# Macaron block with a selective scan on one core: another order for the mixer's first steps, and sequences that begin from a constant zero

## Chip, cores and metric

The kernel runs on one core of a Trainium2 chip. The metric is device time in microseconds (us) of one launch. The kernel before took 5300.96 us (median of 3 runs, 5300.76 to 5301.46). PE is TensorE, DVE is VectorE, ACT is ScalarE, POOL is GpSimd, SP is the engine whose queue issues every DMA here.

## The reference, cut to what matters

Input x is (4, 2048, 512) in fp32: four sequences of 2048 tokens. Three phases follow one another:

```python
x = x + 0.5 * ffn(layernorm(x))        # phase f1
x = x + mixer(layernorm(x))            # phase mx
x = x + 0.5 * ffn(layernorm(x))        # phase f2
```

The mixer, with 1024 inner channels and 16 states for each channel:

```python
x_in = inp - mean(inp); x, z = split(x_in @ W_in)
x = silu(conv1d(x, conv_w, padding=(1, 2)) + conv_b)      # 4 taps
B, C = split(x @ W_x)                                      # 16 each
delta = softplus(x @ W_dt + b_dt)
h[t] = exp(delta[t] * A) * h[t-1] + delta[t] * B[t] * x[t] # h = 0 before t = 0 of each sequence
y = sum_s(h[t, s] * C[t, s]) + x * D
out = (y * silu(z)) @ W_out + inp
```

## The kernel before, in words

Each phase is a block of its own with one hand-ordered instruction stream for each engine, tied together by semaphores; at a phase's end all engines meet. Phase f1 works through 16 chunks of 512 tokens. For its last chunk (`left == 1`) it also centres the mixer's weights W_in (`centre`, DVE L470, with means from PE L651), makes the second layer norm twice, once as `h2` for the mixer's input (`second_norm`, ACT L340) and once as x + norm(x), stored as `xs` for the mixer's residual (`add_second_norm`, ACT L346, after the copies of the transposed `h2`, L354). SP stores `xs` (L218) when that is done, then the transposed `h2` (L227).

Phase mx cuts each sequence into 8 chunks of 256 tokens, 32 chunks in all, numbered i. A chunk has 32 steps n (`NU`): 8 blocks b of 128 channels times 4 groups g of 4 states. One step:

- ACT: four exponentials exp(delta * A) into PSUM banks `ps_da` (L1145), two for each half step.
- POOL: `times_b` (L948) multiplies B with delta*u into `dbu`, for two steps in one instruction (128x2048), ahead of the scans by at most the four buffers `NM`.
- DVE: four scans (L1231, `tensor_tensor_scan`, 128x256), each started from `hst`, the state that the previous chunk left, one number for each partition. Then a product with C for the half whose states stand in PSUM (`hc`, L1243, four buffers `NC`).
- POOL multiplies the other half with C (L961), PE adds all up with an identity matrix (L1384 and L1394), DVE adds the last ones and gates (L1210, L1217).
- ACT keeps the last column of every scan in `hst` (`keep` L1075, `keep_psum` L1093).

Beside the scans of chunk i, the work of chunk i+1 is done at fixed steps, given by tables of due times (`IN_AT`, `GATE_AT`, `DT_AT`, `BC_AT`, ...): PE's input product (L1322), ACT's first conv tap (L1001), DVE's three other taps (L1202, once every four steps), PE's gate product (L1333), PE's delta product (L1351) with ACT's abs, relu, exp and log behind it (L1060 to L1069), PE's B and C product (L1342), which ACT copies (`copy_bc`, L1053) and SP stores and spreads again over the partitions (`spread`, L850). A gate product of block b waits for the taps of block b of the chunk after (`s_cq`), since both use the same two PSUM banks `ps_m`.

For chunk 0 there is no chunk before it. Its own preparation, and what of chunk 1 is due before step 0, is unrolled in each engine's `prologue`, which goes through the due times n from -41 to -1 and issues what is due.

At the start of each of the four sequences DVE's `sequence(b)` waits until ACT has kept every state of the sequence before (`s_st`, `s_kd`) and clears `hst` with a memset (L1259); the scans then wait for it (`s_rst`). The chunks of sequences 1 and 2 lie in one hardware loop, those of 0 and 3 are unrolled around it.

Of the kernel before, what the change touches and what calls it, by code (L numbers as in the profile page):

```python
# [16 lines left out]
ALU = mybir.AluOpType  # L17
# [32 lines left out]
def ffn_phase(nc, name, x_in, w_r, w_k, w_v, mu_r, mu_k, out, ahead, hT_pad=None):  # L50
# [8 lines left out]
    with ExitStack() as ctx:  # L59
# [220 lines left out]
        def _(act):  # L280
# [91 lines left out]
            def body(b, c, i, left):  # L372
# [27 lines left out]
        def _(dve):  # L400
# [102 lines left out]
            def body(b, c, i, left):  # L503
# [180 lines left out]
def mixer_phase(nc, hT_pad, xs_in, ahead, w_dt, w_out, w_k, mu_r, mu_k, bc_dram, out):  # L684
# [8 lines left out]
    with ExitStack() as ctx:  # L693
# [75 lines left out]
        s_rst = sem("state_zeroed")  # L769
# [52 lines left out]
        def over_chunks(eng, prologue, body, sequence=None, epilogue=None):  # L822
# [3 lines left out]
            if sequence:  # L826
                sequence(0)
            for c in range(MC):
                body(c, c % 2)
            with eng.Fori(1, BATCH - 1) as b:  # L830
                if sequence:
                    sequence(b)
                for c in range(MC):
                    body(MC * b + c, c % 2)
            if sequence:
                sequence(BATCH - 1)
            for c in range(MC):
                body(MC * (BATCH - 1) + c, c % 2)
# [4 lines left out]
        def _(sp):  # L843
# [82 lines left out]
        def _(pool):  # L926
# [11 lines left out]
            def times_b(i, n):  # L938

                b, g = divmod(n, NG)  # L940
                if b == 0:
                    pool.wait_ge(s_bl[g], 16 * (i + 1))
                    pool.wait_ge(s_bl[g + 1], 16 * (i + 1))
# [30 lines left out]
            def body(i, par):  # L974
                for n in range(NU):
                    if n % 2 == 0:
                        times_b(i, n)
# [12 lines left out]
            over_chunks(pool, prologue, body, None, epilogue)  # L990

        @block.scalar
        def _(act):
# [107 lines left out]
            def prologue():  # L1101
                act.wait_ge(s_wv, 16 * 6)
                A.preload_act_table_set("silu_and_others")
                for n in range(EARLIEST, 0):
                    for b, c in due_before(IN_AT, n, TAPS):
                        first_tap(c, c, b)
                    if n == DT_AT[0] + RELU:
                        A.preload_act_table_set("natural_log_exp_and_others")
                    for b, c in due_before(DT_AT, n, RELU):
                        relu(c, b)  # L1110
                    for b, c in due_before(GATE_AT, n, ZCOPY):
# [3 lines left out]
                    for b, c in due_before(BC_AT, n, COPY):  # L1115
                        copy_bc(c)
                    for b, c in due_before(DT_AT, n, EXP):
                        exp_neg(c, b)
                    for b, c in due_before(DT_AT, n, LOG):
                        log(c, b)  # L1120
# [413 lines left out]
```

## Time and profile before

| | |
|---|---|
| runs | 5300.76, 5300.96, 5301.46 us |
| profiled execution | 5301.37 us, span 5299.6 us |
| busy in the span | PE 97%, DVE 91%, POOL 76%, ACT 72% |
| phase f1 | 0 to 672 us |
| phase mx | 672 to 4687 us, first scan at 718.12 us |
| phase f2 | 4687 us to the end |

Busy shares are means over three phases with different work; the mixer takes 76% of the span. A row of the timeline gives start, length, engine, line and operation, output and inputs, shapes, how many merged, and in brackets the idle time before and what ended it. "x8" after a matmul of L1333 stands for four products, each recorded twice.

### The profile page before, as it was taken

The numbers are of one execution on the slowest core, as the hardware profiler recorded it, in microseconds if no ns is written. First come the engines' busy times: TensorE is split into PE (matmuls) and PEld (weight loads), VectorE is DVE, ScalarE is ACT, GpSimd is POOL, SyncE is SP. The second block draws the span as 40 slices with busy tenths as digits, with TensorE's granted clock in tenths as the row PEclk, the third lists the DMA queues.
The fourth block names the chain that finished last, engine by engine and source line by source line (L and its number), as shares of the span: only waits on it lengthen the run. The fifth ranks groups of instructions, "written<-read, shape, count | busy, mean of one in ns | idle before, by whom it ended". The sixth has DMA issues, their size and how long they took to land. (4 is left out here: it accounts for less than half of the span.)

```text
span 5299.6 us, 78283 instructions
## 1 busy us (share of the span) xinstructions
PE 5149.5 (97%) x22400; PEld 4133.8 (78%) x22400; DVE 4797.7 (91%) x8052; ACT 3822.1 (72%) x9596; POOL 4033.1 (76%) x1700
## 2 busy tenths in 40 slices
PE   8999989999999999999999999999999999979999
PEld 6777767778777877778777878777777778758887
DVE  6777679999999999999999999999999999966775
ACT  4656568878877888787778878877888887744443
POOL 1111069999999999999999999999999999931110
PEclk9999999999999999999999999999999999989999
DMA  2222231111111111111111111111111111111111
GB/s 82 89 78 82 97 108 45 45 45 53 56 54 48 45 45 45 45 45 45 49 50 49 45 47 55 54 55 45 45 45 45 45 45 45 65 52 56 63 51 45
DMA packets 137340, 291.31 MB, mean 55 GB/s; under 512 B 23280, under 2 KB 40688, under 8 KB 136944
## 3 DMA queue, kind: packets, MB, share of 16 engines
q1 hardware_dynamic: 136944, 286.75, 16.2%
q8 instruction: 161, 2.64, 0.2%
q14 instruction: 235, 1.93, 0.1%
HBM read 218.53 MB, written 68.18 MB: 54 GB/s over the span
## 5 line engine op out<-in xcount | busy, mean ns | idle before, releaser
L948 POOL TENSOR_TENSOR mx_dbu<-mx_bs,mx_du 128x2048 f32<-128x2048 f32 x512 | 2320.1, 4531 | 101.8 <-DVE mx_hp L1231 74.7
L1145 ACT ACTIVATE mx_ps_da<-mx_dl,mx_a 128x256 f32<-128x256 f32 x4096 | 1776.0, 465 | 58.3 <-DVE mx_hp L1231 23.8
L1231 DVE TENSOR_TENSOR_SCAN mx_hp<-mx_ps_da,mx_hst,mx_dbu 128x256 f32<-128x256 f32 x2048 | 1503.1, 734 | 11.1 <-ACT mx_ps_da L1145 8.1
L1231 DVE TENSOR_TENSOR_SCAN mx_ps_da<-mx_ps_da,mx_hst,mx_dbu 128x256 f32<-128x256 f32 x2048 | 1416.9, 738 | 16.3 <-POOL mx_dbu L948 6.9
L961 POOL TENSOR_TENSOR mx_hp<-mx_hp,mx_cs 128x1024 f32<-128x1024 f32 (+1 forms) x576 | 1218.1, 2120 | 2.7 <-ACT mx_hst L1075 2.7
L1384 PE MATMUL mx_ps_y<-mx_hc,mx_ident 128*128 128x256 f32 x4096 | 1054.7, 380 | 2.9 <-ACT mx_ps_y L1014 2.8
L1351 PE MATMUL mx_ps_m<-mx_u,mx_w_dt 128*128 128x256 f32 x4096 | 925.9, 379 | 1.3 <-issue 1.3
L1384 PEld LDWEIGHTS mx_ps_y<-mx_hc,mx_ident 128*128 128x128 f32 x4096 | 779.6, 190 | 111.4 <-ACT mx_ps_y L1014 4.5
L1351 PEld LDWEIGHTS mx_ps_m<-mx_u,mx_w_dt 128*128 128x128 f32 x4096 | 778.1, 190 | 107.5 <-issue 1.7
L1394 PE MATMUL mx_ps_y<-mx_hp,mx_ident 128*128 128x256 f32 x3072 | 837.0, 381 | 15.6 <-POOL mx_hp L961 15.6
L1394 PEld LDWEIGHTS mx_ps_y<-mx_hp,mx_ident 128*128 128x128 f32 x3072 | 580.5, 190 | 183.0 <-issue 88.1
L1243 DVE TENSOR_TENSOR mx_hc<-mx_ps_da,mx_cs 128x512 f32<-128x512 f32 x1024 | 681.9, 666 | 1.1 <-PE mx_ps_y L1384 1.0
L1093 ACT ACTIVATE mx_hst<-mx_ps_da 128x2 f32<-128x2 f32 x1022 | 171.0, 167 | 647.9 <-DVE mx_hc L1243 645.2
L246 POOL TENSOR_TENSOR f_rstd<-f_ve,f_half 128x4 f32<-128x4 f32 x48 | 48.4, 1008 | 704.7 <-DVE f_ve L414 704.6
L1333 PE MATMUL mx_ps_m<-mx_hT,mx_w_in 128*128 128x256 f32 x2048 | 501.4, 387 | 56.3 <-DVE mx_u L1202 55.8
L1333 PEld LDWEIGHTS mx_ps_m<-mx_hT,mx_w_in 128*128 128x128 f32 x2048 | 380.1, 190 | 154.1 <-DVE mx_u L1202 104.9
L1322 PE MATMUL mx_ps_m<-mx_hT,mx_w_in 128*128 128x259 f32 x2048 | 493.2, 383 | 7.2 <-PEq L59 5.2
L1322 PEld LDWEIGHTS mx_ps_m<-mx_hT,mx_w_in 128*128 128x128 f32 x2048 | 390.1, 191 | 107.2 <-issue 48.9
L1361 PE MATMUL mx_ps_c<-mx_w_out,mx_gy 128*128 128x512 f32 x992 | 466.1, 592 | 0.0
L1202 DVE SCALAR_TENSOR_TENSOR mx_u<-mx_ps_m,mx_cw,mx_u 128x256 f32<-128x256 f32 x768 | 365.7, 476 | 48.6 <-ACT mx_u L1001 30.3
L252 POOL TENSOR_TENSOR mx_w_in<-f_xhT 128x2048 f32<-128x2048 f32 x30 | 108.5, 3616 | 317.1 <-ACT f_xhT L302 317.1
L1361 PEld LDWEIGHTS mx_ps_c<-mx_w_out,mx_gy 128*128 128x128 f32 x992 | 188.5, 190 | 131.4 <-issue 118.6
(120 smaller groups left out, 7005.5 us busy)
## 6 DMA issues: line engine op xcount, KB each, us to landing
mx_bs<-bc_scratch SPq DMA_DIRECT2D x128, 512.0 KB, 4.6
mx_cs<-bc_scratch SPq DMA_DIRECT2D x128, 512.0 KB, 3.8
mx_hT<-hT_scratch SPq DMA_DIRECT2D x32, 518.0 KB, 4.1
hT_scratch<-f_h2T SPq DMA_DIRECT2D x16, 1024.0 KB, 8.5
mx_xo<-xs_scratch SPq DMA_DIRECT2D x32, 512.0 KB, 3.6
x_scratch<-mx_xo SPq DMA_DIRECT2D x32, 512.0 KB, 2.9
f_x<-in_L_attn_inp SPq DMA_DIRECT2D x12, 1024.0 KB, 6.4
xs_scratch<-f_x SPq DMA_DIRECT2D x12, 1024.0 KB, 4.4
```

The costliest lines, as they stand in the source:

```text
L948: G.tensor_tensor(dbu[:, n % NM:n % NM + 2].rearrange("p n s t -> p (n s) t"), bs[:, g:g + 2].rearrange("p n s t -> p (n s) t"), bcast(du[ ...
L961: G.tensor_tensor(h, h, cs[:, g:g + k, SD:SG, :], ALU.mult).then_inc(s_pr, k)
L1145: ins = A.activation(ps_da[DA_BANK[p]][:, k, :], dl[:, b % NL, :], ACT.Exp, scale=a_sb[:, b, s:s + 1])
L1202: V.scalar_tensor_tensor(out=q, in0=in_bank(b)[:, step:step + T], scalar=cw[:, step, b:b + 1], in1=q, op0=ALU.mult, op1=ALU.add).then_inc( ...
L1231: ins = V.tensor_tensor_scan(da if half == 0 else hp[:, n % NH, k, :], da, dbu[:, n % NM, s, :], hst[:, b, SG * g + s:SG * g + s + 1], ALU ...
L1243: V.tensor_tensor(hc[:, n % NC, :, :], ps_da[DA_BANK[2 * n]][:, :, :], cs[:, g, 0:SD, :], ALU.mult).then_inc(s_m2, 1)
L1322: ins = M.matmul(in_bank(b)[:, 0:TH], w_in_sb[:, f, b * P:(b + 1) * P], hT[cp][:, f, :], start=(f == 0), stop=(f == NB - 1))
L1333: ins = M.matmul(m_bank(b)[:, 0:T], w_in_sb[:, f, DI + b * P:DI + (b + 1) * P], hT[cp][:, f, PAD_L:PAD_L + T], start=(f == 0), stop=(f == ...
L1351: ins = M.matmul(m_bank(b)[:, 0:T], w_dt_sb[:, k, b * P:(b + 1) * P], u[:, cp, k, :], start=(k == 0), stop=(k == ND - 1))
L1361: ins = M.matmul(ps_c[:, :], gy[:, cp, b, j * P:(j + 1) * P], w_out_sb[:, b, :], start=False, stop=(b == ND - 1), skip_group_check=True)
L1384: ins = M.matmul(y_sum(b), ident[:, :], hc[:, n % NC, k, :], start=False, stop=False, skip_group_check=True)
L1394: ins = M.matmul(y_sum(b), ident[:, :], hp[:, n % NH, k, :], start=False, stop=(g == NG - 1), skip_group_check=True)
```

## The change

Five edits:

1. f1, last chunk: `add_second_norm` leaves ACT; DVE makes the four parts of x + norm(x) with `tensor_scalar`, right after `centre(1)`.
2. mx, sequences: `sequence`, the memset and the semaphore `s_rst` go. In the first chunk of each sequence (`first`) the scans take the constant 0.0 as initial value instead of `hst`, and DVE waits there for no kept state.
3. mx, prologue on ACT: `copy_bc` one due time earlier, ahead of chunk 1's first tap; exp and log of block 0 right behind its abs and relu; the first tap of chunk 1, block 0 after them.
4. mx, prologue on PE: chunk 1's input product of block 0 after the delta product of block 0 instead of ahead of it.
5. mx, B loads and products of chunk 0: SP waits for B of group 0 and of group 1 to land before it issues the next loads; POOL's first `times_b` is two single ones (steps 0 and 1, 128x1024) instead of one double.

```diff
@@ f1, scalar @@
                     copy_h2T(i, range(2, NB))
-                    if left == 1:
-                        add_second_norm(i, c)
@@ f1, vector @@
                 if mixer and left == 1:
                     centre(1)
+                    dve.wait_ge(s_h2, FJ * (i + 1))
+                    for j in range(FJ):
+                        ins = V.tensor_scalar(x[c][:, j, :], x[c][:, j, :], gain2[:, j:j + 1], shift2[:, j:j + 1],
+                                              ALU.mult, ALU.add)
+                    ins.then_inc(s_xs, 1)
@@ mx, sync @@
             for g in range(NG):
                 spread(g, bs, s_bl, 0)
                 spread(g, cs, s_cl, DS)
+                if g < 2:
+                    sp.wait_ge(s_bl[g], 16)
@@ mx, gpsimd @@
-            def times_b(i, n):
+            def times_b(i, n, k):
...
-                G.tensor_tensor(dbu[:, n % NM:n % NM + 2].rearrange("p n s t -> p (n s) t"),
-                                bs[:, g:g + 2].rearrange("p n s t -> p (n s) t"),
-                                bcast(du[:, b % 2, :], 2 * SG), ALU.mult).then_inc(s_m1, 2)
+                G.tensor_tensor(dbu[:, n % NM:n % NM + k].rearrange("p n s t -> p (n s) t"),
+                                bs[:, g:g + k].rearrange("p n s t -> p (n s) t"),
+                                bcast(du[:, b % 2, :], k * SG), ALU.mult).then_inc(s_m1, k)
...
-                    if n % 2 == 0:
-                        times_b(i, n)
+                    if is0(i) and n < 2:
+                        times_b(i, n, 1)
+                    elif n % 2 == 0:
+                        times_b(i, n, 2)
@@ mx, scalar, prologue @@
+                    for b, c in due_before(BC_AT, n + 1, COPY):
+                        copy_bc(c)
                     for b, c in due_before(IN_AT, n, TAPS):
-                        first_tap(c, c, b)
+                        if not (b == 0 and c == 1):
+                            first_tap(c, c, b)
...
                     for b, c in due_before(DT_AT, n, RELU):
                         relu(c, b)
+                        if b == 0:
+                            exp_neg(c, b)
+                            log(c, b)
+                            first_tap(1, 1, 0)
...
@@ mx, vector @@
-                                           hst[:, b, SG * g + s:SG * g + s + 1], ALU.mult, ALU.add)
+                                           0.0 if first else hst[:, b, SG * g + s:SG * g + s + 1], ALU.mult, ALU.add)
...
-            def sequence(b):
-                if not is0(b):
-                    dve.wait_ge(s_st, NU * MC * b)
-                    dve.wait_ge(s_kd, NU * MC * b)
-                V.memset(hst[:, :, :], 0.0).then_inc(s_rst, 1)
-                seq["now"] = b
...
-                    if n == 0:
-                        dve.wait_ge(s_rst, seq["now"] + 1)
-                    if not is0(i):
+                    if not first:
                         dve.wait_ge(s_st, NU * i + (n + 1 - NU))
@@ mx, tensor, prologue @@
                     for b, c in due_before(IN_AT, n):
-                        input_product(c, c, b)
+                        if not (b == 0 and c == 1):
+                            input_product(c, c, b)
+                    if n == DT_AT[0]:
+                        input_product(1, 1, 0)
```

## Rows read from the trace of the kernel before

**Rows 1.** Busy time in three chunks: stretch, length, PE, PEld, DVE, ACT, POOL, clock, DMA.
```profile
718.00:842.00 124.00, 110.51 (x491) 90.36 (x490) 121.75 (x206) 99.24 (x272) 120.49 (x52) 1.00 0.09 31
964.00:1087.00 123.00, 121.82 (x528) 98.00 (x527) 121.47 (x208) 98.99 (x270) 119.99 (x51) 1.00 0.15 48
1704.40:1828.60 124.20, 121.75 (x521) 97.88 (x520) 120.24 (x207) 97.60 (x264) 118.57 (x49) 0.99 0.15 48
```

**Rows 2.** Waits in the mixer, 720 to 4660 us: total, times, longest.
```profile
DVE mx_hp L1231 <- ACT mx_ps_da L1145: 8.1, 29, 0.3
DVE mx_hst L1259 <- ACT mx_hst L1093: 5.5, 3, 3.0
...
PE mx_ps_m L1333 <- DVE mx_u L1202: 53.6, 99, 2.1
```

**Rows 3.** Timeline of DVE around the starts of sequences 1, 2 and 3.
```profile
1703.77 0.74 DVE L1231 TENSOR_TENSOR_SCAN mx_hp<-mx_ps_da,mx_hst,mx_dbu 128x256 f32<-128x256 f32 x1
...
1706.44 1.40 DVE L1231 TENSOR_TENSOR_SCAN mx_ps_da<-mx_ps_da,mx_hst,mx_dbu 128x256 f32<-128x256 f32 x2 [0.51 <-DVE mx_hst L1259]
...
2696.06 0.74 DVE L1231 TENSOR_TENSOR_SCAN mx_hp<-mx_ps_da,mx_hst,mx_dbu 128x256 f32<-128x256 f32 x1
...
2700.46 1.40 DVE L1231 TENSOR_TENSOR_SCAN mx_ps_da<-mx_ps_da,mx_hst,mx_dbu 128x256 f32<-128x256 f32 x2 [0.51 <-DVE mx_hst L1259]
...
3690.05 0.74 DVE L1231 TENSOR_TENSOR_SCAN mx_hp<-mx_ps_da,mx_hst,mx_dbu 128x256 f32<-128x256 f32 x1
...
3692.28 1.40 DVE L1231 TENSOR_TENSOR_SCAN mx_ps_da<-mx_ps_da,mx_hst,mx_dbu 128x256 f32<-128x256 f32 x2
```

**Rows 4.** Timelines of ACT and PE behind those starts.
```profile
2697.32 0.88 ACT L1145 ACTIVATE mx_ps_da<-mx_dl,mx_a 128x256 f32<-128x256 f32 x2
...
1711.18 3.08 PE L1333 MATMUL mx_ps_m<-mx_hT,mx_w_in 128*128 128x256 f32 x8 [1.95 <-DVE mx_u L1202]
...
3697.02 2.00 PE L1333 MATMUL mx_ps_m<-mx_hT,mx_w_in 128*128 128x256 f32 x8 [1.51 <-DVE mx_u L1202]
```

**Rows 5.** DVE instructions by line: count, shortest, median, longest in ns.
```profile
L446 DVE SCALAR_TENSOR_TENSOR mx_w_in<-mx_w_in,f_mu,f_xhT x124: 735/746/758, 27.1 to 606.8; 128x512 f32<-128x512 f32 x124
...
L512 DVE SCALAR_TENSOR_TENSOR f_x<-f_rt,f_x x96: 691/693/4117, 119.6 to 5296.4; 128x512 f32<-128x512 f32 x96
...
L1202 DVE SCALAR_TENSOR_TENSOR mx_u<-mx_ps_m,mx_cw,mx_u x738: 452/484/486, 721.3 to 4514.5; 128x256 f32<-128x256 f32 x185
...
L1217 DVE TENSOR_TENSOR mx_gy<-mx_ps_y,mx_gy x252: 424/425/426, 756.2 to 4637.0; 128x256 f32<-128x256 f32 x126
```

**Rows 6.** Timeline of DVE and ACT in f1, the last two of its last chunk.
```profile
570.79 1.92 DVE L424 TENSOR_SCALAR mx_w_in<-f_x,f_mv,f_rstd 128x512 f32<-128x512 f32 x4 [1.12 <-POOL f_rstd L246]
...
663.97 2.48 DVE L470 TENSOR_TENSOR mx_w_in<-mx_w_in,f_ps_kr 128x512 f32<-128x512 f32 x4 [0.36 <-PE f_ps_kr L651]
...
667.38 2.92 ACT L346 ACTIVATE f_x<-f_x,f_shift,f_gain 128x512 f32<-128x512 f32 x4
```

**Rows 7.** Timelines of the mixer's prologue, and the B loads (median us to landing).
```profile
700.85 2.02 PE L1322 MATMUL mx_ps_m<-mx_hT,mx_w_in 128*128 128x259 f32 x8
702.71 3.61 PE L1351 MATMUL mx_ps_m<-mx_u,mx_w_dt 128*128 128x256 f32 x16
...
703.37 0.36 ACT L1053 ACTIVATE mx_bc<-mx_ps_c 32x256 f32<-32x256 f32 x1
...
709.84 0.56 ACT L1001 ACTIVATE mx_u<-mx_ps_m,mx_cb,mx_cw 128x256 f32<-128x256 f32 x1 [0.62 <-PE mx_ps_m L1322]
...
716.29 0.86 ACT L1145 ACTIVATE mx_ps_da<-mx_dl,mx_a 128x256 f32<-128x256 f32 x2
...
713.52 4.51 POOL L948 TENSOR_TENSOR mx_dbu<-mx_bs,mx_du 128x2048 f32<-128x2048 f32 x1 [2.68 <-DMA mx_bs<-bc_scratch]
...
718.12 1.40 DVE L1231 TENSOR_TENSOR_SCAN mx_ps_da<-mx_ps_da,mx_hst,mx_dbu 128x256 f32<-128x256 f32 x2 [6.02 <-POOL mx_dbu L948]
...
mx_bs<-bc_scratch SPq DMA_DIRECT2D x128, 512.0 KB, 4.6
```

More of the change, by code:

```diff
@@ L768, in mixer_phase @@
         s_out = ahead.s_x2
-        s_rst = sem("state_zeroed")
         block = ctx.enter_context(nc.Block())
@@ L820, in in_bank, with over_chunks @@
             return ps_m[(b + 1) % 2]
[L822 removed]
+        def over_chunks(eng, prologue, body, epilogue=None):
             if prologue:
                 prologue()
[L826 to L827 removed]
             for c in range(MC):
[L829 removed]
+                body(c, c % 2, c == 0)
             with eng.Fori(1, BATCH - 1) as b:
[L831 to L832 removed]
                 for c in range(MC):
[L834 to L836 removed]
+                    body(MC * b + c, c % 2, c == 0)
             for c in range(MC):
[L838 removed]
+                body(MC * (BATCH - 1) + c, c % 2, c == 0)
             if epilogue:
@@ L936, in add_log @@
                 G.tensor_tensor(d, d, en[:, b % 2, :], ALU.add).then_inc(s_dl, 1)
-            def times_b(i, n):
+            def times_b(i, n, k):
                 b, g = divmod(n, NG)
                 if b == 0:
-                    pool.wait_ge(s_bl[g], 16 * (i + 1))
-                    pool.wait_ge(s_bl[g + 1], 16 * (i + 1))
+                    for m in range(k):
+                        pool.wait_ge(s_bl[g + m], 16 * (i + 1))
                 if g == 0:
@@ L972, in prologue, with body @@
                         delta_u(c, c, b)
-            def body(i, par):
+            def body(i, par, first):
                 for n in range(NU):
-                    if n % 2 == 0:
-                        times_b(i, n)
+                    if is0(i) and n < 2:
+                        times_b(i, n, 1)
+                    elif n % 2 == 0:
+                        times_b(i, n, 2)
                     for m, s in due(TIMES_AT, n, i):
@@ L1114, in prologue @@
                         clear_bc(c)
-                    for b, c in due_before(BC_AT, n, COPY):
-                        copy_bc(c)
                     for b, c in due_before(DT_AT, n, EXP):
-                        exp_neg(c, b)
+                        if b > 0:
+                            exp_neg(c, b)
                     for b, c in due_before(DT_AT, n, LOG):
-                        log(c, b)
+                        if b > 0:
+                            log(c, b)
                     if due_before(Z_SILU_AT, n):
@@ L1128, in prologue, with body @@
                         A.preload_act_table_set("natural_log_exp_and_others")
-            def body(i, par):
+            def body(i, par, first):
                 for n in range(NU):
@@ L1222, in last_residual, with scan @@
                 V.tensor_tensor(xo[:, j, :], ps_m[j][:, :], xo[:, j, :], ALU.add).then_inc(s_o, 1)
-            def scan(i, n, half, k):
+            def scan(i, n, half, k, first):
                 b, g = divmod(n, NG)
@@ L1272, in taps, with body @@
                     conv(i + s, (par + s) % 2, b, step)
-            def body(i, par):
+            def body(i, par, first):
                 for n in range(NU):
-                    if n == 0:
-                        dve.wait_ge(s_rst, seq["now"] + 1)
-                    if not is0(i):
+                    if not first:
                         dve.wait_ge(s_st, NU * i + (n + 1 - NU))
@@ L1286, in body @@
                         dve.wait_ge(s_r, NU * i + (n - NH + 1))
-                    scan(i, n, 0, 0)
-                    scan(i, n, 0, 1)
-                    scan(i, n, 1, 0)
+                    scan(i, n, 0, 0, first)
+                    scan(i, n, 0, 1, first)
+                    scan(i, n, 1, 0, first)
                     times_c(i, n)
-                    scan(i, n, 1, 1)
+                    scan(i, n, 1, 1, first)
                     taps(i, par, n, 1)
@@ L1303, in epilogue @@
                     last_residual(j)
-            over_chunks(dve, prologue, body, sequence, epilogue)
+            over_chunks(dve, prologue, body, epilogue)
         @block.tensor
@@ L1411, in prologue, with body @@
                 pe.wait_ge(s_wo, 16)
-            def body(i, par):
+            def body(i, par, first):
                 for n in range(NU):
```

7 lines of the change are left out of this document (3 added, 4 removed).

## The prediction

> **What bounds the kernel now.** I read the page first, then busy time chunk by chunk, then the waits of each engine over the whole mixer, and last the timelines at the four places that the change touches. In a plain chunk of the mixer DVE is busy for 121.47 of 123 us, PE for 121.82 and POOL for 119.99 [rows 1]: three engines within 2 us of each other, so whoever is relieved hands over to the next at once. The waits say who leads. Over the mixer PE waited 53.6 us for DVE's conv taps, in 99 places, while DVE's own largest wait (for ACT's exponentials) sums to 8.1 us in pieces of 0.3 us at most [rows 2]. So DVE's stream of scans, products and taps sets the pace, with PE close behind. An instruction taken out of DVE's stream counts fully until PE or POOL is in the way.
>
> DVE stands still for longer at four places only: before the first scan (6.02 us, for POOL's product) [rows 7], and at the starts of sequences 1, 2 and 3, where the memset waits for ACT's kept states, 5.5 us in all [rows 2].
>
> **Edit 2a, the stall at a sequence's start.** Scans that follow without a wait start 0.66 us apart (1.40 us for two, the second being 0.74 long) [rows 3]. The last scan of sequence 0 starts at 1703.77, so the next could start at 1704.43; it starts at 1706.44. That is 2.01 us. For sequence 3: 3690.05 + 0.66 = 3690.71 against 3692.28, 1.57 us. For sequence 2: 2696.06 + 0.66 = 2696.72 against 2700.46, 3.74 us, but there the loop jumps back, and ACT's first exponentials of the chunk end only at 2697.32 + 0.88 = 2698.20 [rows 4]; DVE's own jump is not shown apart. So 0 to 2.26 us can go there; I take 1.6, near its upper end, since ACT's row is the nearest. Sum: 2.0 + 1.6 + 1.6 = 5.2 us. What is late next is the exponentials of step 0, in sequences 1 and 3 made before the last scans end.
>
> **Edit 2b, the constant instead of a pointer.** This is the largest term, and the trace has no scan with a constant. It does have pairs of nearest kin. A three-operand instruction of 128x512 with a per-partition scalar (L446) takes 746 ns, one with a constant (L512) 693: 53 less. At 128x256, L1202 with a per-partition scalar takes 484, L1217 without any scalar 425: 59 less [rows 5]. I take the mean, 56 ns for each scan, with 0 and 59 as bounds, and a loss of the same 59 as the far end. A chunk has 128 scans (32 steps of 4), so DVE's stream in the first chunk of a sequence shortens by 128 x 0.056 = 7.2 us, in four of 32 chunks.
>
> A rule of the Trainium skill speaks against this term. "DVE: scalar operands, raw-bit mode, write accounting and state across instructions", section "Scalar operands", says that a pointer scalar is one value per partition and does not take up the second tensor stream. Read as the whole cost, it would make this term zero; that is the second case below. The rows above do show a fixed difference per instruction, the same at two lengths, which a claim about streams doesn't exclude.
>
> How much of 7.2 us gets through depends on who is next. Chunk 8 (first of sequence 1) is 124.20 us long and PE is busy for 121.75 of it: 2.45 us free [rows 1]. PE's gate product behind the stall also ran slowly, 3.08 us where the one at 3697.02 took 2.00 [rows 4], after 1.95 us of idle against 1.51; without the stall it has no such idle, so 1.1 us more comes back. PE can thus end that chunk 3.5 us earlier. Beyond this DVE may run ahead of PE, bounded by the four `hc` buffers: from 0 to about one step of 3.2 us (four scans at 0.66 and one product); I take 2 us. So chunk 8 gains 3.5 + 2 = 5.5 us in all, stall included, while DVE alone would allow 2.0 + 7.2 = 9.2. For sequence 2 the same 5.5; for sequence 3, whose gate product was not slow, 4.5. POOL has 124.20 - 118.57 = 5.6 us free there [rows 1], just no limit. In the chunk after, DVE is slower than PE again, so it keeps its lead. Three sequences: 15.5 us.
>
> In chunk 0 PE is no limit (110.51 us busy), POOL is (120.49 of 124) [rows 1]: 3.5 us at most, plus what it runs ahead. I take 3.5; bounds 0 and 7.2.
>
> **Edit 1.** The store of `xs` waits for ACT's four parts, which end at 667.38 + 2.92 = 670.30. DVE is through with centring at 663.97 + 2.48 = 666.45; four `tensor_scalar` of the same shape took 1.92 us [rows 6], end 668.37: 1.93 us earlier. The two stores are SP's last issues in f1, so the phase's end moves with them; their landing is waited for by SP ahead of the residual's load, which nobody needs until later. Below, times of the mixer are first kept on the old scale, and 1.9 is taken off at the end.
>
> **Edits 3, 4 and 5.** Before, the first scan waited for POOL's double product (713.52 to 718.03), and that for B's load [rows 7]. Now: PE's delta product of block 0 takes the place of the input product at 700.85 and ends near 704.5 (3.61 long). ACT's four activations behind it, about 0.45 each overlapping (the exponentials' pair takes 0.86), end near 706.1. `copy_bc` runs near 700.9 instead of 703.37, so B's loads are issued 2.4 us earlier; the first is alone with C's of its group and at 4.6 us lands near 707.5. POOL's single product takes half of 4.51 and ends near 710.1. B's second group is issued when the first lands and is there near 712.1, its product near 714.4. The loads of groups 2 and 3 follow, landing near 717 to 718; the double product on them would end near 724, and scans of step 2 come at 727. So POOL is no longer late.
>
> But ACT is. Chunk 1's input product of block 0 now ends near 706.3; its first tap ends 0.56 later at 706.9; DVE's three taps (3 x 0.48, with waits 1.5) end at 708.4; gate product 1 of chunk 0 waits for them. It takes 1.9, the input product of block 1 another 1.9, so ACT's tap of block 1 starts at 712.3 instead of 709.84. From that tap to the first exponentials ACT needs 716.29 - 709.84 = 6.45 us of silus, table loads and the second delta block, none of which moved. They start at 718.75, and the first scan at 719.6. Less 1.9: 717.7 against 718.12, a gain of 0.4 us. Bounds: if ACT's tail were not delayed, 716.29 + 0.86 - 1.9 = 715.3, a gain of 2.9; PE now idles some 2.2 us ahead of that gate product, and if it then runs it and what follows as slowly as at 1711.18 (1.1 us, and some for the next product), a loss of 1.3.
>
> **Sum.** 0.4 + 3.5 + 15.5 = 19.4 us. The profiled execution took 5301.37 us, 0.4 above the median, its span 5299.6; nothing in the 1.8 us outside the span moves. 5301.4 - 19.4 = 5282.0; from the median, 5281.6. I say 5281.6.
>
> **The rivals.**
> - *A constant saves nothing in a scan.* For it: no row shows a scan with one, and the scan's feedback may hide the operand's fetch. Against it: the two pairs of rows. Then 0.4 + 5.2 = 5.6 us is left: 5295.4. Chance 0.22.
> - *It saves, but PE and POOL take it back.* DVE gets no lead over PE, and chunk 0 gains nothing because POOL's products are late from the first step on. Then the three sequences give 3.5 + 3.5 + 2.5 = 9.5, the start 0.4: 5291.1. For it: both are busy for 98% of a plain chunk. Against it: PE's long waits for DVE's taps. Chance 0.08.
> - *The other side: a scan with a constant is longer.* The place is the 512 scans of four chunks; if the constant enters the scan over another path at 59 ns more, 512 x 0.059 = 30 us, less the 5.6: 24 us slower, 5325. It decides from 32 ns on ((10.6 + 5.6) / 512). For it only that a scan keeps a running value and must be seeded. Chance 0.03.
>
> **How the numbers follow.** About 0.2%, 10.6 us, is what a measurement of this kernel can tell from no change. The forecast has 0.67; its own range is 5276 (56 ns, PE lead of a full step, a start 2.9 earlier) to 5289. To hold 8 of 10 the range must reach into the no-saving case, to 5297, and at the low end to 5274 for a DVE lead larger than one step. Faster: 0.67 and a quarter of the second rival, 0.69. Same: 0.22 + 0.06 = 0.28. Slower: 0.03.
>
> **What would show it.** In the scan's rows by line the first chunks' scans at about 0.68 us and the others at 0.74; back-to-back starts of 0.60. No memset; scans across the sequence starts at 1704 without a pause, and PE's 1.95 us ahead of the gate product gone, that product at about 1.9 us. Chunk 8 with PE busy nearly throughout, and DVE with waits for PE or POOL that it doesn't have now. The first phase's end 1.9 us earlier, ACT's first exponentials 0.5 us later than now on the clock of the span, and the first scan ended by ACT, not POOL. The prediction is wrong in its main step if those scans still take 0.74, and in its cap if the first chunks shorten by the full 7 us.

## The result: 5283.1 us, and where the 17.8 us came from

The changed kernel took 5283.12 us (median of 7 runs, 5280.74 to 5286.02), the kernel before 5300.96 (5299.48 to 5302.75, 7 runs): ratio 0.9967, 95% interval 0.9956 to 0.9977. Forecast were 5281.6 and a range of 5274 to 5297. The profiled execution took 5285.19 us with a span of 5283.4; the one of before had a span of 5299.6, so the spans differ by 16.2.

The page of the changed kernel, part 1 and one group of part 5 (count, then busy time and mean ns of one, then idle time before):

```profile
PE 5144.7 (97%) x22400; PEld 4135.8 (78%) x22400; DVE 4769.6 (90%) x8052; ACT 3816.4 (72%) x9592; POOL 4031.3 (76%) x1701
...
L1238 DVE TENSOR_TENSOR_SCAN mx_hp<-mx_ps_da,mx_hst,mx_dbu 128x256 f32<-128x256 f32 x1792 | 1312.0, 732 | 10.2 <-ACT mx_ps_da L1152 7.6
```

On the page DVE's busy time moves most: it was 4797.7 us in the kernel before, 28 us more. The rest has to be found by stage. The scans are the first thing to ask for. The changed kernel's scans by line (shortest, median, longest in ns, first and last start in us):

```profile
L1238 DVE TENSOR_TENSOR_SCAN mx_ps_da<-mx_ps_da,mx_hst,mx_dbu x1792: 723/732/760, 840.3 to 4655.7; 128x256 f32<-128x256 f32 x200
L1238 DVE TENSOR_TENSOR_SCAN mx_hp<-mx_ps_da,mx_hst,mx_dbu x1792: 715/736/751, 841.6 to 4657.6; 128x256 f32<-128x256 f32 x200
L1238 DVE TENSOR_TENSOR_SCAN mx_ps_da<-mx_ps_da,mx_dbu x256: 668/673/699, 720.1 to 3797.3; 128x256 f32<-128x256 f32 x128
L1238 DVE TENSOR_TENSOR_SCAN mx_hp<-mx_ps_da,mx_dbu x256: 658/676/692, 721.7 to 3799.0; 128x256 f32<-128x256 f32 x128
```

The last two rows are the four first chunks: 59 and 60 ns shorter each. How much of it arrives is read from the start of each chunk's first scan, counted off in the timeline of DVE (128 scans a chunk):

| | before | after | gain |
|---|---|---|---|
| mixer's first product | 671.98 | 670.81 | 1.2 |
| first scan of chunk 0 | 718.12 | 720.12 | -3.2 more, -2.0 in all |
| first scan of chunk 1 | 840.05 | 840.25 | 1.8 more, -0.2 |
| last scan of sequence 0 to first of chunk 9 | 1703.77 to 1830.84 | 1703.83 to 1825.43 | 5.5 |
| last scan of sequence 1 to first of chunk 17 | 2696.06 to 2824.87 | 2690.63 to 2813.30 | 6.1 |
| last scan of sequence 2 to first of chunk 25 | 3690.05 to 3815.80 | 3678.46 to 3799.59 | 4.6 |
| first scan of chunk 31 | 4555.1 | 4538.3 | 16.8 in all |

The other chunks take 123.4 to 124.2 us in either kernel (chunk 30 takes 121.6 before and 121.4 after). Chunk 9, right behind a shortened one, takes 123.8 in both: what chunk 8 gains isn't given back.

Timeline of DVE in the changed kernel at the starts of sequences 1, 2 and 3, which answers [rows 3]:

```profile
1703.83 0.74 DVE L1238 TENSOR_TENSOR_SCAN mx_hp<-mx_ps_da,mx_hst,mx_dbu 128x256 f32<-128x256 f32 x1
1704.48 1.25 DVE L1238 TENSOR_TENSOR_SCAN mx_ps_da<-mx_ps_da,mx_dbu 128x256 f32<-128x256 f32 x2
...
2690.63 0.74 DVE L1238 TENSOR_TENSOR_SCAN mx_hp<-mx_ps_da,mx_hst,mx_dbu 128x256 f32<-128x256 f32 x1
2692.75 1.28 DVE L1238 TENSOR_TENSOR_SCAN mx_ps_da<-mx_ps_da,mx_dbu 128x256 f32<-128x256 f32 x2 [1.38 <-ACT mx_ps_da L1152]
...
3678.46 0.74 DVE L1238 TENSOR_TENSOR_SCAN mx_hp<-mx_ps_da,mx_hst,mx_dbu 128x256 f32<-128x256 f32 x1
3679.12 1.25 DVE L1238 TENSOR_TENSOR_SCAN mx_ps_da<-mx_ps_da,mx_dbu 128x256 f32<-128x256 f32 x2
```

The stall is gone in sequences 1 and 3; in sequence 2, behind the loop's jump, 2.12 us remain from scan to scan, ended by ACT's exponentials, where it had been 4.40. Busy time in the changed kernel's chunk 0, a plain chunk, chunk 8 and chunk 9 (columns as in [rows 1], which this answers):

```profile
720.00:840.00 120.00, 110.36 (x488) 89.86 (x487) 113.13 (x202) 99.16 (x273) 116.08 (x47) 1.00 0.08 27
...
964.00:1087.00 123.00, 121.82 (x528) 98.10 (x527) 121.45 (x208) 99.16 (x270) 119.98 (x50) 1.00 0.15 48
...
1704.40:1825.40 121.00, 120.86 (x526) 98.12 (x525) 115.31 (x209) 99.36 (x271) 119.15 (x50) 1.00 0.15 49
1825.40:1949.40 124.00, 123.27 (x535) 99.22 (x534) 122.20 (x209) 99.19 (x271) 121.96 (x52) 1.00 0.15 48
```

In chunk 8 PE is idle for 0.14 us of 121, where [rows 1] had 2.45; DVE now has 5.7 us to spare there. The rows count 526 of PE's matmuls in chunk 8 and 535 in chunk 9, those cut by an edge of the stretch included; 524 and 532 start between DVE's first scans, and 528 in a plain chunk. DVE ran ahead by some 4 matmuls, and PE finished them in the next chunk, which had the room. And PE's gate product of that chunk, which answers [rows 4]:

```profile
1709.13 1.89 PE L1329 MATMUL mx_ps_m<-mx_hT,mx_w_in 128*128 128x256 f32 x8
```

No idle time ahead of it, and 1.89 us instead of 3.08. Waits of the changed kernel in the mixer (total, times, longest), which answer [rows 2]:

```profile
PE mx_ps_m L1329 <- DVE mx_u L1209: 36.0, 80, 1.3
...
DVE mx_hp L1238 <- ACT mx_ps_da L1152: 17.8, 48, 1.2
DVE mx_ps_da L1238 <- ACT mx_ps_da L1152: 9.8, 8, 5.3
DVE mx_hc L1250 <- PE mx_ps_y L1380: 4.4, 6, 1.0
```

PE's waits for DVE fall from 53.6 to 36.0; DVE's waits for ACT's exponentials rise from 8.1 to 17.8 at the half whose scans go to `mx_hp`. Of the 9.8 at the other half 5.3 stand before the first scan, where the kernel before waited for POOL.

**The start.** Timeline of DVE in the changed kernel, end of f1 and first scan:

```profile
664.80 2.48 DVE L468 TENSOR_TENSOR mx_w_in<-mx_w_in,f_ps_kr 128x512 f32<-128x512 f32 x4 [0.36 <-PE f_ps_kr L654]
667.20 1.91 DVE L526 TENSOR_SCALAR f_x<-f_x,f_gain,f_shift 128x512 f32<-128x512 f32 x4
...
720.12 1.28 DVE L1238 TENSOR_TENSOR_SCAN mx_ps_da<-mx_ps_da,mx_dbu 128x256 f32<-128x256 f32 x2 [5.29 <-ACT mx_ps_da L1152]
```

Edit 1 does what it says: the four parts end at 669.11, 1.2 earlier than ACT's at 670.30 [rows 6], although centring ran 0.83 us later in this execution; against centring it is 2.0. The phase's end moves with it: from the end of centring to the mixer's first product it is 5.54 us before and 3.52 here, and no run leaves edit 1 out. But from the mixer's first product to the first scan the changed kernel needs 49.3 us where it was 46.1. PE, ACT and POOL there, same kernel, same view:

```profile
692.50 2.81 PE L1329 MATMUL mx_ps_m<-mx_hT,mx_w_in 128*128 128x256 f32 x8 [2.21 <-DVE mx_u L1209]
695.24 4.46 PE L1338 MATMUL mx_ps_c<-mx_u,mx_w_x 128*32 128x256 f32 x16
699.64 3.72 PE L1347 MATMUL mx_ps_m<-mx_u,mx_w_dt 128*128 128x256 f32 x16
703.20 1.92 PE L1318 MATMUL mx_ps_m<-mx_hT,mx_w_in 128*128 128x259 f32 x8
707.33 3.59 PE L1329 MATMUL mx_ps_m<-mx_hT,mx_w_in 128*128 128x256 f32 x8 [2.22 <-DVE mx_u L1209]
...
712.72 0.56 ACT L1001 ACTIVATE mx_u<-mx_ps_m,mx_cb,mx_cw 128x256 f32<-128x256 f32 x1 [1.37 <-PE mx_ps_m L1318]
...
719.16 0.86 ACT L1152 ACTIVATE mx_ps_da<-mx_dl,mx_a 128x256 f32<-128x256 f32 x2
...
709.73 2.34 POOL L946 TENSOR_TENSOR mx_dbu<-mx_bs,mx_du 128x1024 f32<-128x1024 f32 x1 [0.64 <-DMA mx_bs<-bc_scratch]
...
728.09 4.53 POOL L946 TENSOR_TENSOR mx_dbu<-mx_bs,mx_du 128x2048 f32<-128x2048 f32 x1 [2.87 <-DVE mx_hp L1238]
```

POOL's first products are there by 712.07, 8 us ahead of the scan; ACT's tap, 2.9 us later than in [rows 7], is what is late. Ahead of it PE stood for 2.22 us and then needed 3.59 us for gate product 1. The granted clock over that product (columns as above, clock third from the end):

```profile
707.30:710.80 3.50, 3.47 (x9) 2.82 (x10) 0.00 (x0) 0.00 (x0) 2.86 (x2) 0.53 0.82 305
```

0.53 of full speed is 1.27 GHz in the mean, close to the lower of the two levels, 1.2.

### The profile page after: what moved, and what is told of

Same layout as the page of the kernel before. It is cut to its first block and busy times, and to the rows that moved or that the text cites. A ratio compares the mean times of both kernels' runs of the same rounds, so it can differ in the third digit from the quotient of the medians.

```text
span 5283.4 us, 78175 instructions
## 1 busy us (share of the span) xinstructions
PE 5144.7 (97%) x22400; PEld 4135.8 (78%) x22400; DVE 4769.6 (90%) x8052; ACT 3816.4 (72%) x9592; POOL 4031.3 (76%) x1701
## 3 DMA queue, kind: packets, MB, share of 16 engines
q1 hardware_dynamic: 136944, 286.75, 16.2%
## 5 line engine op out<-in xcount | busy, mean ns | idle before, releaser
L946 POOL TENSOR_TENSOR mx_dbu<-mx_bs,mx_du 128x2048 f32<-128x2048 f32 (+1 forms) x513 | 2320.7, 4524 | 83.8 <-DVE mx_hp L1238 53.0
L1238 DVE TENSOR_TENSOR_SCAN mx_hp<-mx_ps_da,mx_hst,mx_dbu 128x256 f32<-128x256 f32 x1792 | 1312.0, 732 | 10.2 <-ACT mx_ps_da L1152 7.6
L1238 DVE TENSOR_TENSOR_SCAN mx_ps_da<-mx_ps_da,mx_hst,mx_dbu 128x256 f32<-128x256 f32 x1792 | 1238.5, 736 | 9.5 <-issue 2.4
L1390 PE MATMUL mx_ps_y<-mx_hp,mx_ident 128*128 128x256 f32 x3072 | 836.7, 381 | 22.0 <-POOL mx_hp L959 21.7
```

What stands on the lines that cost most here:

```text
L946: G.tensor_tensor(dbu[:, n % NM:n % NM + k].rearrange("p n s t -> p (n s) t"), bs[:, g:g + k].rearrange("p n s t -> p (n s) t"), bcast(du[ ...
L1238: ins = V.tensor_tensor_scan(da if half == 0 else hp[:, n % NH, k, :], da, dbu[:, n % NM, s, :], 0.0 if first else hst[:, b, SG * g + s:SG ...
L1390: ins = M.matmul(y_sum(b), ident[:, :], hp[:, n % NH, k, :], start=False, stop=(g == NG - 1), skip_group_check=True)
```

## Experiments

Each is the changed kernel with the edit shown. They ran in three groups, each on one chip beside the kernel before: kernels 1 to 4 (before 5302.56), 5 to 8 (5300.60) and 9 to 11 (5299.91). The changed kernel itself stands in the second group as kernel 7 and in the third as kernel 11, but not in the first. "Chunk 0 in" is the time from its first scan to the first scan of chunk 1.

**1. Pointer instead of constant.** The first chunks' scans start from a fixed column of the conv bias, so these sequences don't begin with zero. Nothing is waited for.

```diff
-    0.0 if first else hst[:, b, SG * g + s:SG * g + s + 1], ALU.mult, ALU.add)
+    cb[:, 0:1] if first else hst[:, b, SG * g + s:SG * g + s + 1], ALU.mult, ALU.add)
```

> The changed kernel, but in the first chunk of each sequence the scans take their initial value from a fixed column in SBUF (the conv bias) by pointer instead of the constant 0.0; nothing waits for it. So each sequence begins from that column, not from zero. Theory: a pointer costs a scan about 60 ns whatever it points to. Then all scans take 0.73 to 0.74 us, the first chunks of sequences 1 to 3 gain only their stall (2.0, 2.3 and 1.6 us) and PE has idle time in them again; time 5295 to 5297, some 13 us above the changed kernel. Rival, that the gain came from freeing the scans of hst (its waits, its write by ScalarE): scans stay at 0.67 us and the time at 5283.

Measured: 5295.86 us, ratio 0.9988 (0.9979 to 0.9997). Its scans by line:

```profile
L1238 DVE TENSOR_TENSOR_SCAN mx_ps_da<-mx_ps_da,mx_cb,mx_dbu x256: 729/735/758, 716.4 to 3805.4; 128x256 f32<-128x256 f32 x128
L1238 DVE TENSOR_TENSOR_SCAN mx_hp<-mx_ps_da,mx_cb,mx_dbu x256: 723/740/751, 718.0 to 3807.3; 128x256 f32<-128x256 f32 x128
```

They last as long as the scans on `hst`, with no stall and no dependence. So the 60 ns are the price of the operand's kind, and the rival is out. The stall alone (edit 2a) is worth 2.5 us from the last scan of sequence 0 to the first of chunk 9 (124.59 against 127.07), and 2.6 and 1.6 us for the next two sequences.

**2. The old start.** Edits 3, 4 and 5 undone, edits 1 and 2 kept (shown are POOL's and PE's lines; ACT's and SP's go back in the same way).

```diff
-                    if is0(i) and n < 2:
-                        times_b(i, n, 1)
-                    elif n % 2 == 0:
+                    if n % 2 == 0:
                         times_b(i, n, 2)
...
-                        if not (b == 0 and c == 1):
-                            input_product(c, c, b)
-                    if n == DT_AT[0]:
-                        input_product(1, 1, 0)
+                        input_product(c, c, b)
```

> The changed kernel with edits 3, 4 and 5 undone (prologue order of ScalarE and TensorE, B loads and first B product as before); edits 1 and 2 stay. Theory: those edits cost the start 3.2 us (first scan 49.4 us after the mixer's first product instead of 46.2), so the time falls by about 3 us, to 5280, with the first scan at 46.2 us again and ended by the B product. Rival, that an earlier B product pays later in chunk 0: chunk 0 gets longer by what the start gains, time 5283 or above.

Measured: 5281.87 us, ratio 0.9962 (0.9949 to 0.9976). First scan at 716.02, ended by POOL after 6.00 us, and 44.85 us after the mixer's first product where 46.2 was expected; chunk 0 in 119.7 us. The time is 1.9 us above the 5280 expected. It lies 1.3 us below the first median of the changed kernel, but 20.7 us below the kernel before of its own group, where the changed kernel lay 17.8 below its own: 1 to 3 us, then, by two comparisons that are both across groups. The rival, a chunk 0 that lengthens by what the start gains, is out: it is 0.4 us shorter.

**3. The old order, the new loads.** Edit 4 and the reordering of ACT's exp, log and first tap undone; `copy_bc` stays early, edit 5 stays.

```diff
-                        if not (b == 0 and c == 1):
-                            first_tap(c, c, b)
+                        first_tap(c, c, b)
...
-                        if b == 0:
-                            exp_neg(c, b)
-                            log(c, b)
-                            first_tap(1, 1, 0)
...
-                    if n == DT_AT[0]:
-                        input_product(1, 1, 0)
```

> The changed kernel with only part of edits 3 and 4 undone: copy_bc stays one due time earlier and edit 5 stays (waits between the B loads, two single B products), while exp and log of block 0 and the first tap and the input product of chunk 1, block 0 are back in the order of before. Theory: loads issued 2.4 us earlier and single products free the first scan from the B product; ScalarE's exponentials set it, at about 45.3 us after the mixer's first product, 4.1 us before the changed kernel; time 5279. Rival, that the waits between B loads are the cost: step 2's double product comes late and scans wait for it, time above that of the old start.

Measured: 5281.32 us, ratio 0.996 (0.9946 to 0.9974), 2.3 us above the expected time. First scan at 716.49, 45.2 us after the mixer's first product, as expected; chunk 0 in 120.1 us. The first scan is now ended by ACT.

**4. The stall put back.** Constants stay; DVE waits for the kept states at each sequence's start as before, without the memset.

```diff
+                if first and not is0(i):
+                    dve.wait_ge(s_st, NU * i)
+                    dve.wait_ge(s_kd, NU * i)
```

> The changed kernel, but VectorE again waits at the start of sequences 1 to 3 until all states of the sequence before are kept (the memset stays away, the constant stays). Theory, TensorE sets the pace of a first chunk: the stall comes back as TensorE's idle before the gate product and as that product's slower run, 3.1, 3.5 and 1.5 us, so about 8 us above the changed kernel, 5291. Rival, VectorE sets it: only the stall itself, 5.9 us, 5289, or nothing if VectorE catches up behind it with its faster scans, 5283.

Measured: 5285.74 us, ratio 0.9969 (0.9958 to 0.9981). The same stretches as in the table take 122.62, 123.78 and 122.12 us, 1.0 to 1.1 more than in the changed kernel, 3.1 in all. Expected were some 8, which missed. Timeline of DVE and PE in this kernel:

```profile
1702.66 1.28 DVE L1238 TENSOR_TENSOR_SCAN mx_ps_da<-mx_ps_da,mx_dbu 128x256 f32<-128x256 f32 x2 [1.48 <-ACT mx_hst L1093]
...
1707.16 2.00 PE L1332 MATMUL mx_ps_m<-mx_hT,mx_w_in 128*128 128x256 f32 x8 [1.26 <-DVE mx_u L1209]
```

DVE stood for 1.48 us, PE behind it for 1.26, and the product ran at full speed; I had carried over the 1.95 us and the slow product of the kernel before. Once the constants have made PE the bound, DVE's stall costs only what PE loses by it: at the three places PE stands for 1.26, 0.68 and 0.98 us, 2.9 of the 3.1. The two halves of edit 2 don't add: for sequence 1, 2.5 (stall alone) and 4.45 (constant with the stall kept: 127.07 - 122.62) would be 6.9, together they give 5.5.

**5. The constant in all 32 chunks.** No chunk takes over the state of the one before, so only each chunk's own part is computed.

```diff
-    0.0 if first else hst[:, b, SG * g + s:SG * g + s + 1], ALU.mult, ALU.add)
+    0.0, ALU.mult, ALU.add)
```

> The changed kernel with the constant 0.0 as initial value in all 32 chunks: the state is not carried from chunk to chunk, all else (waits, kept states) stays. Theory: TensorE is the limit of a chunk whose scans are faster. Then each of the 28 other chunks shortens from about 124.0 to about 120.9 us, not by the 7.7 us that VectorE would allow (128 scans at 0.060), so the time falls by 28 x 3.1 = 87 us, to about 5196, with TensorE busy for over 99% of every chunk. Rival, VectorE alone sets the pace: 28 x 7.7 = 216 us, 5067.

Measured: 5246.51 us (2 runs), ratio 0.9899 (0.988 to 0.9917): 35.25 us below the changed kernel of the same group (kernel 7, 5281.76), not the 87 that I expected. Busy time in 600 us of it, and its waits in the mixer:

```profile
1200.00:1800.00 600.00, 599.32 (x2604) 486.24 (x2603) 570.52 (x1026) 487.93 (x1333) 593.76 (x247) 1.00 0.14 47
```

```profile
DVE mx_hp L1238 <- ACT mx_ps_da L1152: 89.1, 179, 1.3
...
DVE mx_hc L1250 <- PE mx_ps_y L1380: 22.7, 33, 1.0
DVE mx_ps_da L1238 <- POOL mx_dbu L946: 22.3, 57, 0.8
...
PE mx_ps_m L1329 <- DVE mx_u L1209: 3.7, 4, 1.3
```

PE is busy for 99.9%, and a chunk takes 121.7 us outside the loop and 122.3 inside, where PE stands for some 0.5 us of it. That is what PE can hold for its 528 matmuls. The first chunks of the changed kernel take 120.9, 120.5 and 120.5, less than PE's own rate, and hold only 524, 525 and 523 matmuls: at 0.23 us each (121.7 / 528) 3 to 5 matmuls are 0.7 to 1.2 us of the difference of 1.2 to 1.8. They are done in the chunk behind. This is DVE's lead, which can be gained once for each stretch in which DVE had been the slower one. With nothing slow behind it, as here, there is no second time. My expectation had taken the first chunks' length for PE's rate (and 124.0 for a plain chunk of mostly 123.5).

**6. Single products at steps 4 and 5.** Kernel 3 with POOL's product for steps 4 and 5 of chunk 0 cut in two, so that the first half waits for one buffer only.

```diff
-                    pool.wait_ge(s_sc, 2 * NU * i + 2 * (n - NM + 2))
+                    pool.wait_ge(s_sc, 2 * NU * i + 2 * (n - NM + k))
...
-                    if is0(i) and n < 2:
+                    if is0(i) and (n < 2 or n in (4, 5)):
```

> The kernel with the old tap and product order and early B copy, plus two single B products for steps 4 and 5 of chunk 0, the first of which needs only step 0's scans and not step 1's. Theory: GpSimd's stream of products, which stands still 1.7 us ahead of steps 4 and 5, is the bound of chunk 0, which then shortens by about 1.3 us (120.1 to 118.8), time about 1 us below the kernel without it. Rival, chunk 0 is bound elsewhere (its length doesn't follow GpSimd): it stays at 120.1.

Measured: 5278.61 us, ratio 0.996 (0.9946 to 0.9973). Chunk 0 in 118.57 us, 1.5 less than without the cut (1.3 expected). The time is 2.6 us below kernel 8, the same kernel without the cut, where 1 was expected; what is over is not explained by chunk 0.

**7 and 8. The changed kernel and kernel 3 again**, beside 6.

> The changed kernel again, in one job with the others, so that they are compared on one chip. Expected 17.5 us below the kernel before, and its first scan 26 to 27.6 us after the start of TensorE's first gate product.

> The kernel with the old tap and product order and early B copy again, beside the changed one. Theory: its first scan comes 23.5 us after the start of the first gate product, 3 to 4 us before the changed kernel's, so it is 3 us faster than that one. Rival: the start is evened out by GpSimd's products in chunk 0, no difference.

Measured: 5281.76 us (0.9967, 0.9954 to 0.9979) and 5281.25 us (0.9963, 0.9949 to 0.9977). The two don't differ in time (0.5 us), and the 3 us that I expected did not come, though in the timelines kernel 3 comes from gate product 0 to the first scan in 23.5 us both times and the changed kernel in 26.0 and 27.6. That is the rival's outcome, but not by its reason: chunk 0 takes 120.1 and 120.2 us, so nothing is evened out there.

**9 to 11. Kernel 6 again; single products on the old start; the changed kernel a third time.** Kernel 10 is kernel 2 with the diff of 6 (for steps 4 and 5 only), kernel 11 is unaltered.

> The kernel of e6_single45 once more, beside the changed kernel on the same chip. Theory: the two single B products for steps 4 and 5 save 1.6 us of chunk 0 (118.6 against 120.2 us from its first scan to the first scan of chunk 1), and the prologue without edits 3 and 4 reaches the first scan about 2 us sooner, so 3 to 4 us less than the changed kernel in the time, about 5278.5. Rival: the distance of 3 us measured before was the clock at the mixer's first products, which differs from run to run; then both come out within 1 us of each other.

> The changed kernel with edits 3 to 5 undone (the start of the kernel before), and with single B products for steps 4 and 5 of chunk 0. Theory: the first scan as in e2_oldstart, ended by POOL's double product after a wait of 6 us, 24.3 us behind the start of gate product 0; chunk 0 in 118.2 us where e2_oldstart took 119.7. Time about 5280.3, 1.5 below e2_oldstart's 5281.9. Rival: chunk 0 stays at 119.7, since with the double product at the start POOL is no later at steps 4 and 5 than DVE's scans allow; then 5281.9.

> The changed kernel again, unaltered, as the measure for the two others of this call: first scan 26 to 28 us behind the start of gate product 0, chunk 0 in 120.2 us, time 5281.8 to 5283.1 by the two medians so far.

Measured: 5278.32 us (ratio 0.9958, 0.9945 to 0.9972), 5278.01 (0.9958, 0.9944 to 0.9971) and 5283.22 (0.9968, 0.9955 to 0.998). Timeline of POOL in kernel 2, then in kernel 10:

```profile
723.58 4.53 POOL L944 TENSOR_TENSOR mx_dbu<-mx_bs,mx_du 128x2048 f32<-128x2048 f32 x1 [1.64 <-DVE mx_hp L1227]
```

```profile
721.09 2.36 POOL L944 TENSOR_TENSOR mx_dbu<-mx_bs,mx_du 128x1024 f32<-128x1024 f32 x1
723.40 2.35 POOL L957 TENSOR_TENSOR mx_hp<-mx_hp,mx_cs 128x1024 f32<-128x1024 f32 x1
725.71 2.36 POOL L944 TENSOR_TENSOR mx_dbu<-mx_bs,mx_du 128x1024 f32<-128x1024 f32 x1
```

POOL's standstill of 1.64 us is gone, and chunk 0 takes 118.2 us instead of 119.7. Kernels 9 and 10 differ by 0.3 us in time, so the early loads of kernel 9 are worth nothing that shows; both medians lie 5 us below that of the changed kernel, and their slowest runs (5279.4 and 5280.8) just below its fastest (5280.84), though the intervals of the ratios overlap. In the profiled executions 1.5 to 1.9 us of it lie in chunk 0 and 3.6 to 4.2 ahead of the first scan. In the second group the same comparison, kernel 6 against kernel 7, gave 3.2 us. The rivals of kernels 9 and 10 (within 1 us of the changed kernel; chunk 0 unchanged) are out; both were faster than expected in time, kernel 10 by 2.3 us.

**The start of all these kernels side by side** (profiled execution of each, us). The second column runs from the mixer's first product to gate product 0, the third gives the lengths of gate products 0 and 1, and so says which of PE's two stops of 2.2 us was followed by a slow one:

| kernel | first product to gate product 0 | gate product 0, 1 | gate product 0 to first scan | chunk 0 | first scan of chunk 1 | span |
|---|---|---|---|---|---|---|
| before | 21.7 | 2.79, 1.89 | 24.4 | 121.9 | 840.05 | 5299.6 |
| 2, old start | 20.6 | 2.73, 1.89 | 24.25 | 119.7 | 835.74 | 5279.6 |
| 10, old start, single | 20.6 | 2.76, 1.89 | 24.3 | 118.2 | 833.41 | 5276.2 |
| 3 and 8, old order | 21.6; 21.5 | 2.88, 1.89; 3.00, 1.89 | 23.5; 23.5 | 120.1; 120.1 | 836.61; 837.15 | 5280.5; 5280.4 |
| 9, old order, single | 20.6 | 2.91, 1.89 | 23.5 | 118.6 | 833.22 | 5275.9 |
| 6, the same | 19.0 | 1.99, 1.89 | 21.9 | 118.6 | 830.37 | 5273.6 |
| changed | 21.7 | 2.81, 3.59 | 27.6 | 120.1 | 840.25 | 5283.4 |
| 11, changed | 20.6 | 2.70, 3.65 | 27.7 | 120.1 | 838.98 | 5282.4 |
| 7, changed | 20.6 | 3.10, 1.99 | 26.0 | 120.2 | 836.80 | 5279.4 |
| 1 and 4, new order | 19.0; 19.0 | 1.99, 3.66; 2.00, 3.67 | 26.0; 26.1 | 122.1; 120.2 | 838.49; 836.64 | 5292.0; 5283.9 |

For the kernels with edit 2 whole, span less the first scan of chunk 1 is 4442.6 to 4443.9 us: whatever the start gains or loses goes to the end of the program unchanged. Timeline of PE in kernel 7 and in kernel 6:

```profile
690.62 3.10 PE L1329 MATMUL mx_ps_m<-mx_hT,mx_w_in 128*128 128x256 f32 x8 [2.22 <-DVE mx_u L1209]
...
705.44 1.99 PE L1329 MATMUL mx_ps_m<-mx_hT,mx_w_in 128*128 128x256 f32 x8 [2.21 <-DVE mx_u L1209]
```

```profile
689.90 1.99 PE L1322 MATMUL mx_ps_m<-mx_hT,mx_w_in 128*128 128x256 f32 x8 [2.21 <-DVE mx_u L1202]
...
700.71 1.89 PE L1322 MATMUL mx_ps_m<-mx_hT,mx_w_in 128*128 128x256 f32 x8
```

After a stop of 2.2 us the next product ran in 2.0 us or in 2.7 to 3.7, in the same code. The new order has two such stops, the old one one: there chunk 1's input product runs ahead of the delta product, and the taps that gate product 1 waits for are made beside that. Each slow stretch costs 1.6 to 1.7 us by these rows (27.6 against 26.0; 23.5 against 21.9).

The second column shows a third place where the clock differs between executions, and it lies ahead of everything that edits 3 to 5 touch. Busy time from the mixer's first product to gate product 0 in kernel 6, then in the changed kernel:

```profile
670.90:689.90 19.00, 15.06 (x64) 11.77 (x64) 11.61 (x24) 7.58 (x13) 0.47 (x2) 1.00 1.02 372
```

```profile
670.80:692.50 21.70, 17.85 (x64) 13.68 (x64) 11.57 (x24) 7.57 (x13) 0.46 (x2) 0.87 1.03 374
```

The granted clock was 1.00 in the one and 0.87 in the other, with 64 matmuls in both. Counted from the mixer's first product, kernels 1 and 4 with the new order reach the first scan in 45.1 us, as soon as kernels 2, 3, 8 and 10 with the old one (44.9 to 45.2): full speed at the first products and at gate product 0 made up for their slow gate product 1.

## Why the prediction held, and where its sizes were off

- **What bounds the kernel:** held. DVE led, PE was close behind and took over as soon as DVE was relieved (PE idle in chunk 8 from 2.45 to 0.14 us).
- **Edit 2b's price:** forecast 56 ns a scan from two pairs of other instructions, measured 59 and 60, and shown to be the operand's kind by kernel 1. The Trainium skill, "DVE: scalar operands, raw-bit mode, write accounting and state across instructions", section "Scalar operands", has a pointer scalar as one value per partition that takes no second tensor stream. No run here shows the streams. Read as "it costs nothing", which was my first rival, it disagrees with these traces: 735 and 740 ns in kernel 1 against 673 and 676.
- **The cap by PE:** held in its mechanism. Forecast 5.5, 5.5 and 4.5 us for the three sequences, 15.5 in all; measured 5.5, 6.1 and 4.6, 16.2 in all, where DVE alone would have allowed 9.2 for the first. Its two parts were off against each other: by kernel 5's rate of 122.3 us PE's room in sequence 1 was 127.07 - 0.66 - 122.3 = 4.1 us where 3.5 was taken, and the lead 122.3 - 120.9 = 1.4 where 2 was. The room was taken too small since the slow clock outlasted the gate product. PE's work right behind it took 1.67 us before and 1.03 after (rows below the list). That is 0.6 us on top of the gate product's 1.2 (3.08 against 1.89), where I had 1.1 for all. In sequence 2, which I gave the same 5.5, the gate product of the kernel before took 3.67 us.
- **Edit 2a:** the stalls went as forecast (2.0 and 1.6; for sequence 2, 2.3 where 1.6 was taken, at its upper end). What that is worth depends on who is the bound: taken away alone 2.5, 2.6 and 1.6 us (kernel 1, DVE the bound), on top of the constants 1.0 to 1.1 each (kernel 4, PE the bound).
- **Edit 1:** forecast 1.9 us, read 2.0 between centring and the mixer's first product.
- **The start:** this step was mis-sized. That ACT's tap would be late and POOL no longer was right. Inside the mixer I took a loss of 1.5 us (the 0.4 gained being 1.9 - 1.5); the profiled execution shows 3.2, the bound that I had named for a slow clock at gate product 1. Kernel 7, where that product ran in 1.99 us, shows 26.0 against 24.4 us, a loss of 1.6. The taken value is thus right for that case, and two of the three profiled executions of the changed kernel (and kernels 1, 4 and 5) were the other. The bound would have been the better value, since the stop of 2.2 us was in my own working and a stop of 1.95 with a slow product stood in [rows 4]. But it was no certainty; in chunk 0 of the kernel before, after a stop of 1.98 us, a gate product ran in 1.99 (rows below).
- **Chunk 0:** forecast 3.5 us, measured 1.8. POOL did limit it, but by the order of its first products. The cap was worked out from POOL's idle time in the chunk, and part of that idle time isn't to be had: at step 4 POOL's double product needs two free buffers at once. POOL stands there for 2.87 us in the changed kernel, and for 2.28 of the 3.5 us in the kernel before (rows below). Kernels 6, 9 and 10 show it: with the product cut in two, 118.2 to 118.6 us, a gain of 3.3 to 3.7, the forecast's size.
- **The sum:** -1.2 (edit 1's 2.0 less the 0.8 that f1 ran later) + 3.2 - 1.8 - 16.2, and -0.8 in all other chunks together, give -16.8 us at the first scan of chunk 31, against -19.4 forecast; the medians differ by 17.8. The start's miss (2.4 with f1's 0.8) and chunk 0's (1.7) have one sign, the sequences' 0.7 and the 0.8 elsewhere the other. That the median came within 1.5 us of the forecast is thus in part luck: misses of 4.1 us met others of 1.5, and the profiled execution lay 2.1 us above the median.

The rows named in the list, PE and POOL in the kernel before, then PE in the changed kernel:

```profile
722.87 1.99 PE L1333 MATMUL mx_ps_m<-mx_hT,mx_w_in 128*128 128x256 f32 x8 [1.98 <-DVE mx_u L1202]
...
1714.06 1.67 PE L1394 MATMUL mx_ps_y<-mx_hp,mx_ident 128*128 128x256 f32 x4
...
726.16 4.52 POOL L948 TENSOR_TENSOR mx_dbu<-mx_bs,mx_du 128x2048 f32<-128x2048 f32 x1 [2.28 <-DVE mx_hp L1231]
```

```profile
1710.86 1.03 PE L1390 MATMUL mx_ps_y<-mx_hp,mx_ident 128*128 128x256 f32 x4
```

The step that I would not defend by this case is that edits 3 to 5 gain anything. Edits 3 and 4 go with a start 1.6 us longer or more in every timeline where gate product 0 was slow (26.0 to 27.7 us against 24.4 and less from gate product 0 to the first scan); where it was fast, in kernels 1 and 4 against 6, the start was 4.1 us longer. The medians show it beside kernels 9 and 10 (together with the 1.5 to 1.9 of the single products), but hardly beside kernels 2, 3 and 8, which lie only 0.5 to 1.8 us below the changed kernel. Why those three are not faster is not settled. Two things of their profiled executions belong to it: phase f1 ended up to 2 us later (the mixer's first product at 671.2 to 672.0 against 670.0 to 670.8), and kernels 3 and 8 spent 0.9 to 1.0 us more than kernels 7 and 11 between that product and gate product 0. Both lie in code that is the same in all of them, and one profiled execution of a kernel doesn't say how often each case comes.

**The better version** is kernel 10 or kernel 9: edits 1 and 2, the old order of PE's and ACT's first steps, and single B products where POOL waits for two buffers; 5278.0 and 5278.3 us against 5283.2 of the changed kernel on the same chip and 5299.9 of the kernel before, with 5 or 6 runs each. Kernel 6, the same as 9, gave 5278.6 against 5281.8 in another group.

## What to carry to other kernels

When three engines are within 2% of each other, price a relief of the leading one by the room of the next one in that very stretch, plus a lead that is gained once, and don't take the length of the shortened stretch for a rate. Idle time of an engine is room only where its instructions can start earlier; look for the ones that wait for two things at once. A reordering that lets TensorE stop for some 2 us in a prologue should be charged with the slow product behind it: here 15 of 19 stops of 2.2 us had one, and those that can be compared cost 1.6 to 1.7 us each.

## What the runs showed of the hardware

- A scan of 128x256 in fp32 takes 673 to 676 ns with a constant initial value and 732 to 740 with a value read from a column per partition, whether that column was just written or never changes.
- TensorE after a stop: after 0.7 to 1.5 us the next gate product ran in 2.00 us (kernel 4 at three places, and [rows 4]); after 1.95 us in 3.08 [rows 4], but after 1.98 us in 1.99 in the same execution; after 2.2 us, in 13 profiled executions with 19 such stops, in 1.99 to 2.00 four times and in 2.7 to 3.7 fifteen times, with a granted clock of 0.53 over one of the slow ones. Which of the two comes differs between executions of the same code, and the length of the stop alone doesn't tell.
- The first scan of chunk 1 waits 1.7 to 1.8 us for ACT's kept state in every kernel with the constant, which it did not in the kernel before; the shorter chunk 0 arrives there before the state is kept. Kernel 1, whose first scans are as long as before, has no such wait.
